# Moving the transposes of the output weights within a group of self-attention

## The diff under test

In each group, the four output-weight transposes (`woT`) leave the places behind the first half's query tiles. The first goes ahead of the first half's weighted values (`mixed(j, 0)`), the second behind them, the third and fourth behind the second half's scores and `mx`. The last query tile of the second half moves ahead of the weighted values, and the next group's first query weights move behind the second scores. Each output product (`out`) now also waits on TensorE until VectorE has split the group's last output-weight tile.

```diff
--- before.py
+++ after.py
@@ -989,10 +989,10 @@
         for j in range(KVH):
             more = qk_weights(j + 1) if j + 1 < KVH else []
             steps += [("kT", j, a) for a in range(HALVES)]
-            for g in range(G):
-                steps += [("qT", j, g, 0), ("woT", j, g)]
+            steps += [("qT", j, g, 0) for g in range(G)]
             steps += [("qT", j, 0, 1), ("sc", j, 0), ("mx", j, 0), ("qT", j, 1, 1), ("nm", j, 0), ("qT", j, 2, 1)]
-            steps += mixed(j, 0) + [("qT", j, 3, 1)] + more[:2] + [("sc", j, 1), ("mx", j, 1), ("out", j, 0)] + more[2:3]
+            steps += [("qT", j, 3, 1), ("woT", j, 0)] + mixed(j, 0) + [("woT", j, 1)] + more[:1] + [("sc", j, 1), ("mx", j, 1), ("woT", j, 2), ("woT", j, 3)]
+            steps += more[1:2] + [("out", j, 0)] + more[2:3]
             steps += [("out", j, 1), ("nm", j, 1)] + more[3:4] + [("out", j, 2)] + mixed(j, 1)
             steps += [("out", j, 3)] + more[4:]
             if j + 1 < KVH:
@@ -1173,6 +1173,8 @@
                     source = {"sc": lambda: ("qT", s[1], G - 1, s[2]), "out": lambda: ("oT", s[1], s[2] // (NT // 2), BT - 1),
                               "kT": lambda: ("wkT", s[1]), "qT": lambda: ("wqT", s[1], DCH - 1)}.get(s[0])
                     settled = [] if source is None else [by_dve[source()]]
+                    if s[0] == "out":
+                        settled += [by_dve["woT", s[1], G - 1]]
                     if s == ("v", NT - 1):
                         settled = [by_dve["xT", NT - 1]]
                     emptied = [] if n is None or n < NB or jobs[n - NB] in by_act else [by_dve[jobs[n - NB]]]
```

## What the kernel has to compute

```python
q = (x @ wq.T).reshape(b, t, N_HEADS, HEAD_DIM).transpose(0, 2, 1, 3)
k = (x @ wk.T).reshape(b, t, N_KV_HEADS, HEAD_DIM).transpose(0, 2, 1, 3)
v = (x @ wv.T).reshape(b, t, N_KV_HEADS, HEAD_DIM).transpose(0, 2, 1, 3)
...
scores = jnp.einsum('bhtd,bhsd->bhts', q, k_full) / np.sqrt(HEAD_DIM)
attn = _masked_softmax(scores, mask)
out = jnp.einsum('bhts,bhsd->bhtd', attn, v_full)
out = out.transpose(0, 2, 1, 3).reshape(b, t, N_HEADS * HEAD_DIM)
return out @ wo.T
```

## The kernel as it stood

| what | value |
|---|---|
| median of three runs | 1059.68 us |
| the profiled execution's own time | 1054.72 us |
| its span | 1052.9 us |
| TensorE (PE) busy, of the span | 1007.4 us, 96% |
| VectorE (DVE) busy, of the span | 619.5 us, 59% |
| ScalarE (ACT) busy, of the span | 388.6 us, 37% |
| 400 to 660 us: PE, DVE, ACT busy of 260 us | 253.98, 147.76, 47.98 us |
| 400 to 660 us: granted clock of TensorE | 1.00 |
| TensorE's wait for cross-attention weights (`p_kcq`), up to 32.55 us | 2.35 us |
| four transposes of one weight tile (445.89 us) on PE | 0.60 us; the next begins 0.44 us later |
| 32 score products of one half (446.86 us) on PE | 1.08 us |
| one query tile (418.53 us): 12 matmuls on PE | 0.39 us each; the tile behind it begins 2.80 us later |

### Profiler output for the unedited kernel

The page is one execution under the profiler, slowest core; times in us unless marked ns, Lnnn a source line. Parts: engine busy times, 40 slices in busy tenths (PEclk is TensorE's granted clock), DMA queues, the critical chain, the costliest instruction groups (busy, mean ns, idle before and its releaser), DMA issues. The chain is left out here.

```text
span 1052.9 us, 15812 instructions
## 1 busy us (share of the span) xinstructions
PE 1007.4 (96%) x5804; PEld 841.8 (80%) x5805; DVE 619.5 (59%) x1070; ACT 388.6 (37%) x731; POOL 328.4 (31%) x256
## 2 busy tenths in 40 slices
PE   9889999998899999999999999989999999999997
PEld 8888888877578878788787877878888888888886
DVE  4647778788745533654737367762556727456361
ACT  3356766775332201211202112431534515534241
POOL 0248585865010000000000000081255634465262
PEclk9789999999999999999999999699999999999999
DMA  9503343348542122111101003761357544657200
GB/s 340 154 2 101 98 124 100 103 131 256 200 175 80 40 72 78 40 51 40 30 22 40 1 1 130 270 241 73 118 194 253 165 164 140 237 197 254 68 24 27
DMA packets 76455, 127.28 MB, mean 121 GB/s; under 512 B 12679, under 2 KB 25703, under 8 KB 75376
## 3 DMA queue, kind: packets, MB, share of 16 engines
q1 hardware_dynamic: 70480, 111.85, 31.6%
q0 software_dynamic: 4880, 12.59, 3.7%
q10 hardware_dynamic: 1040, 2.10, 0.6%
HBM read 112.03 MB, written 17.89 MB: 123 GB/s over the span
## 5 line engine op out<-in xcount | busy, mean ns | idle before, releaser
L66 PE MATMUL f_up<-f_w_hi,f_xT_lo 128*128 128x512 f32 x320 | 128.6, 402 | 1.4 <-DVE f_xT_lo L61 1.4
L68 PE MATMUL f_up<-f_w_hi,f_xT_hi 128*128 128x512 f32 x320 | 125.1, 391 | 0.0
L67 PE MATMUL f_up<-f_w_lo,f_xT_hi 128*128 128x512 f32 x320 | 124.7, 390 | 0.0
L1354 DVE TENSOR_TENSOR f_w_lo<-f_raw,f_w_hi 128x1024 fp32r<-128x1024 f32 (+1 forms) x61 | 109.1, 1817 | 3.4 <-issue 1.9
L1449 ACT CAST f_w_hi<-f_raw 128x2048 fp32r<-128x2048 f32 x48 | 91.9, 1916 | 39.1 <-PE f_up L68 18.3
L1354 POOL TENSOR_TENSOR f_w_lo<-f_raw,f_w_hi 128x2048 fp32r<-128x2048 f32 x17 | 93.9, 5548 | 24.2 <-ACT f_w_hi L1449 24.2
L1063 POOL COPY s_v<-s_v_all 128x1024 f32<-128x1024 f32 x4 | 4.2, 1042 | 300.3 <-PE s_ring L68 300.3
L633 ACT ACTIVATE x_attn<-x_score,x_negmax 128x257 f32<-128x257 f32 x128 | 59.1, 475 | 46.5 <-DVE x_negmax L661 46.5
L66 PEld LDWEIGHTS f_up<-f_w_hi,f_xT_lo 128*128 128x128 f32 x320 | 60.1, 188 | 13.1 <-DVE f_xT_lo L61 1.6
L68 PEld LDWEIGHTS f_up<-f_w_hi,f_xT_hi 128*128 128x128 f32 x320 | 60.0, 188 | 13.1
L67 PEld LDWEIGHTS f_up<-f_w_lo,f_xT_hi 128*128 128x128 f32 x320 | 60.3, 188 | 11.5
(11 more groups left out here) (309 smaller groups left out, 2500.0 us busy)
## 6 DMA issues: line engine op xcount, KB each, us to landing
f_raw<-in_w SPq DMA_DIRECT2D x32, 1024.0 KB, 5.0
f_raw<-in_ffn_wo SPq DMA_DIRECT2D x16, 1024.0 KB, 7.2
ctx_out<-ctx_tile SPq DMA_DIRECT2D x32, 256.0 KB, 3.7
o_raw<-ctx_out SPq DMA_DIRECT2D x8, 1024.0 KB, 5.1
x_more_end<-last_key_weights SPq DMA_DIRECT2D x22, 256.0 KB, 3.5
p_wq<-in_Wq SPq DMA_DIRECT2D x4, 1024.0 KB, 10.1
x_raw<-in_ctx SPq DMA_DIRECT2D x32, 128.0 KB, 3.3
o_wo<-in_Wo SPq DMA_DIRECT2D x16, 256.0 KB, 5.4
```

The source lines that it names most:

```text
L66: nc.tensor.matmul(out, lhs_lo, rhs_hi, start=first, stop=False)
L67: nc.tensor.matmul(out, lhs_hi, rhs_lo, start=False, stop=False)
L68: return nc.tensor.matmul(out, lhs_hi, rhs_hi, start=False, stop=last)
L1354: return engine.tensor_tensor(w_lo[:, p, at], raw[:, p, at], w_hi[:, p, at].bitcast(F32), ALU.subtract)
```

## A guess before measuring

The prediction took TensorE to set the end of self-attention. Its terms summed as 1059.7 - 2.6 (removed wait) + 25.6 (added wait) + 10 (clock) = 1092.7 us; it predicted 1092 us, between 1081 and 1099.

## Timing with the edit

Change in run time: +2.9%.

The kernel after took 1088.04 us (median of four runs, 1086.43 to 1090.96), the kernel before 1059.85 us beside it (1057.29 to 1061.64). The ratio is 1.0287, with a 95% interval of 1.0263 to 1.0310. By the medians that is 28.2 us slower, by the ratio 30.4 us. The profiled execution took 1086.43 us, with a span of 1084.7 us.

The account below looks back on a forecast made before the run.

Parts of the forecast that it names:

- The added wait: Ahead of each group's first output product, TensorE stalls some 6.4 us for the last output-weight split, four times: +25.6 us.
- The removed wait: Ahead of each group's first weighted values, the wait (0.65 us in the first group) goes in all four: -2.6 us.
- The clock: Behind each group's stall TensorE's clock falls to 1.2 GHz, 2.5 us lost per group: likeliest +10 us, none if it holds.
- the weight of 0.8: Weight put on the loss of 2.5 us per group to products at the lower clock behind the stalls.
- The way to a faster kernel: Second softmax does not delay third and fourth transposes' casts and splits: about 1057 us; chances 0.03 faster, 0.03 within 0.3%.

## Review

### Why the prediction was right

The prediction of 1092 us, with a range of 1081 to 1099, was right: 1088.04 us.

**Main cause.** The change put the third and fourth output-weight transposes behind the second softmax in the one list of steps that all engines walk. TensorE made these transposes at once, but their casts on ScalarE stood behind the second softmax's exponential, and their splits on VectorE behind its four operations. Each group's first output product needs them. TensorE stood still for 6.14 us in the first group and for 24.8 us over the four. With only those two transposes returned to the first queries, the kernel took 1059.05 us, as against 1086.31 us for the changed and 1055.50 us for the old kernel on the same chip. With them in front of the softmax instead of behind it, the wait was 8.6 us in place of 24.8. The wait makes about 22 of the 31 us by which self-attention grew in the traces, the lower clock behind it about 9.

- *The added wait.* The prediction counted 10.8 us from the start of the weighted values to the last split, 4.4 us until TensorE arrives, a stall of 6.4 us and 25.6 us in all. The trace has 10.75 us (442.15 to 452.90), 4.67 us and 24.8 us. The Trainium skill, "TensorE: Matmul & The Clock Gate", section "Architectural detail: the array is 16× 32×32, not 1× 128×128", says that ScalarE and VectorE work as strict queues. The trace agrees: a cast whose input was ready at 446.38 us started at 451.01, behind the exponential.
- *The removed wait.* Predicted 2.6 us: the wait before each group's first weighted values goes, the second stays. The trace has 4.7 us in eight waits before, 2.1 us in four after. This was right, and it is a tenth of what the new wait costs.
- *The clock.* Predicted: the stall makes the clock fall from 2.4 to 1.2 GHz, likeliest 10 us. In the first group the granted clock was 0.50 from 453 to 458 us, after the stall, and three matmuls took 1.28 us instead of 0.69. With 25 products that nobody reads put into each stall, the first output product came as late as before, but the clock stayed at 1.00 and the kernel took 1079.92 us instead of 1086.31. Within self-attention the traces with and without these products are 9.3 and 9.5 us apart; the medians' 6.4 us are known to several us only. The mechanism is shown, and the term of 10 us was about right: it is four times 2.5 us, the loss if the clock surely falls, without the weight of 0.8 that the prediction named, and the four groups lost 1.3 to 2.8 us each. The Trainium skill, "TensorE: Matmul & The Clock Gate", section "Wait — 56ns, not 53.3ns?", puts the start-to-start time of a 512-column matmul at 426.7 ns on the lower clock; the 1.28 us for three agree with it.
- *The way to a faster kernel.* The prediction's other side was that the softmax would not hold the casts and splits back, for about 1057 us. It did hold them back. Even without that the moves are no gain: with the third and fourth transposes among the first queries TensorE still waits 5.6 us in all for the second tile's split, which comes behind the splits of the weighted values, and the kernel took 3.6 us more than the old one.

The sum by the traces: 24.8 - 2.6 = 22.2 us of waits and 9.3 to 9.5 us for the clock make 31.5 to 31.7 us; self-attention grew by 31.2 and 31.0 us in two traces of the changed kernel. Predicted were 25.6 - 2.6 + 10 = 33.0 us, so both added terms were a little large. For the whole kernel the medians gave 28.2 us in the first comparison (30.4 us by its ratio) and 30.8 us on another chip; which part of the program holds the rest of the distance to 1092 us stays open.

### What to carry to other kernels

When all engines walk one list of steps, moving a step of TensorE also moves its cast and split on the other engines: count when the last of them ends there, not when TensorE issues the step. A transpose that looks free on TensorE costs a stall if a chain of softmax operations stands between it and its consumer. And price a stall of several microseconds on TensorE twice, once for itself and once for the products behind it that may run at the lower clock; filling the stall with products that nobody reads separates the two.

### What the runs showed of the hardware

With the third and fourth transposes put in front of the second softmax, TensorE stalled for 2.07 us in each of the first three groups and for 2.35 us in the fourth. The granted clock fell behind the first and the fourth of these stalls and held behind the second and third, in one and the same execution (0.72, 1.00, 1.00 and 0.83 in the windows behind them). Behind the first, the products still took 0.39 to 0.50 us each up to the one that starts at 449.72 us, a microsecond after TensorE had gone on, and 0.63 us each from 450.34. With the same two transposes back among the first queries, stalls of 1.15 and 1.16 us left the clock at 1.00 in three groups, and one of 2.17 us in the fourth was followed by the lower clock (0.72). In the changed kernel stalls of 6.1 to 6.4 us were followed by it in all four groups (0.83 or 0.84 over each group's window of 20 to 22 us). So of stalls of one length some were followed by the lower clock and some were not, and what decides it stays open. Behind the long stalls, too, the cost varied from group to group, from 1.3 to 2.8 us, with the number of products that ran slow (6 to 13).

```profile
440.00:460.00 20.00, 13.86 (x117) 11.17 (x116) 10.55 (x18) 6.28 (x12) 0.00 (x0) 0.83 0.16 53
```

This is the first of those windows of the changed kernel.
